# An embedding-bag kernel on eight cores: index block behind the third piece of rows, last table split like the others, final multiply that sums itself, VectorE copies the last sums but one

### What is the reference?

```python
def _mlp(x, w1, b1, w2, b2):
    h = jax.nn.relu(x @ w1.T + b1)
    return jax.nn.relu(h @ w2.T + b2)
# 2048 samples, 26 tables of 12500 rows x 64, bags of 50 rows
dense_x = _mlp(dense_features, d_w1, d_b1, d_w2, d_b2)              # 512 -> 512 -> 64
pooled = jax.vmap(lambda tbl, idx: jnp.take(tbl, idx, axis=0).sum(axis=1))(emb_tables, sparse_features)
emb_x = jnp.transpose(pooled, (1, 0, 2)).reshape(B, -1)
features = jnp.concatenate([dense_x, emb_x], axis=1)
logits = _mlp(features, o_w1, o_b1, o_w2, o_b2)                      # 1728 -> 512 -> 1
```

### What was edited?

- The index block of tables 2i and 2i+1 was asked for in the loop's odd iteration behind the fourth piece of the table before; it is now asked for in the even iteration ahead of that, behind the third piece of rows.
- The last table's fourth piece is rounded by ScalarE and split by VectorE like the other pieces, and multiplied full-wide.
- The sums of the last table but one are copied by VectorE, ahead of the last table's pieces, in place of ScalarE.
- The multiply at the end writes its sum through `accum_out`; the two `tensor_reduce` go.
- The low one-hots of the second round are made behind the first round's high ones and its weighting, not ahead of them.

```diff
--- before.py
+++ after.py
@@ -101,6 +101,7 @@
 GATHERS = GATHERED * UNITS
 IDX_LOADS = -(-NS // IDX_TABLES)
 COUNTED_STEPS = NS * CHUNKS
+SPLIT_PIECES = NS * SPLITS + 1
 STEPS = COUNTED_STEPS + LATE + ROW_BLOCKS + 1
 
 
@@ -117,6 +118,8 @@
 
 def split_piece(s):
 
+    if s == NS * SPLITS:
+        return NS * PIECES - 1
     return PIECES * (s // SPLITS) + s % SPLITS
 
 
@@ -360,13 +363,13 @@
                     load_piece(PIECES * t)
                 not_ahead_of(base_step + 1)
                 load_piece(PIECES * (t - 1) + SPLITS)
-                if t % IDX_TABLES == 1 and t > 1 and (t + 1) // IDX_TABLES < IDX_LOADS:
-                    load_idx((t + 1) // IDX_TABLES)
                 if t < NS:
                     not_ahead_of(base_step + 4)
                     load_piece(PIECES * t + 1)
                     not_ahead_of(base_step + 8)
                     load_piece(PIECES * t + 2)
+                if t % IDX_TABLES == 0 and t // IDX_TABLES + 1 < IDX_LOADS:
+                    load_idx(t // IDX_TABLES + 1)
                 if t == 2:
                     sp.wait_ge(first_hidden_added, 1)
                     sp.dma_start(w_ends[:, :], ow2_in).then_inc(last_w_loaded, 16)
@@ -376,7 +379,7 @@
                     weights += 1
             for n in range(weights, len(order)):
                 load_weights(n)
-            sp.wait_ge(final_step, 2 * UNITS + 1)
+            sp.wait_ge(final_step, UNITS + 1)
             sp.dma_start(out.rearrange("(k p) a -> k (p a)", p=P), y_rows[:, :]).then_inc(y_stored, 16)
             sp.wait_ge(y_stored, 16)
 
@@ -472,15 +475,16 @@
                 q, first = divmod(a * ROW_BLOCK, PIECE)
                 m = PIECES * t + q
                 split = SPLITS * t + q
-                if first == 0 and q < SPLITS:
+                if first == 0 and (q < SPLITS or t == NS - 1):
                     pe.wait_ge(piece_split, split + 1)
                 elif first == 0:
                     pe.wait_ge(piece_loaded[q], 16 * (t + 1))
                 for r in range(ROW_BLOCK):
                     row = a * ROW_BLOCK + r
-                    if q < SPLITS:
+                    if q < SPLITS or t == NS - 1:
                         mm = pe.matmul(acc[:, 0:NB], planes[:, split % RING, first + r, :, :].rearrange("p s d -> p (s d)").bitcast(F32R),
-                                       counted_row(t, a, r).bitcast(F32R), start=(row == 0), stop=False)
+                                       counted_row(t, a, r).bitcast(F32R), start=(row == 0),
+                                       stop=(row == LOW - 1))
                     else:
                         half = row % 2
                         mm = pe.matmul(acc[half * D:(half + 1) * D, 0:NB], raw[:, row, :], counted_row(t, a, r),
@@ -542,7 +546,7 @@
 
             def turn_y():
 
-                pe.wait_ge(final_step, 2 * UNITS)
+                pe.wait_ge(final_step, UNITS)
                 pe.wait_ge(ident_halved, 1)
                 pe.matmul(turned[0:UNITS, 0:P], y[:, :], ident[:, :], start=True, stop=True).then_inc(y_turned, 1)
 
@@ -639,7 +643,7 @@
 
             pieces = 0
             for i in range(COUNTED_STEPS):
-                while pieces < NS * SPLITS and piece_due(split_piece(pieces)) <= i + ACT_LEAD:
+                while pieces < SPLIT_PIECES and piece_due(split_piece(pieces)) <= i + ACT_LEAD:
                     if pieces % SPLITS not in DVE_ROUNDED:
                         round_piece(pieces)
                     pieces += 1
@@ -647,12 +651,12 @@
                 for o in range(5):
                     if i == (DENSE_FIRST + 2 * o if o < 4 else DENSE_LAST) + 2:
                         dense_layer(o)
-                if i % CHUNKS == LATE + ROW_BLOCKS and i >= CHUNKS:
+                if i % CHUNKS == LATE + ROW_BLOCKS and CHUNKS <= i < COUNTED_STEPS - 1:
                     copy_sums(i // CHUNKS - 1)
                 for g in range(GATHERS):
                     if i == unit_step(g) + TURN_STEP + 1:
                         copy_gathered(g)
-            for n in range(pieces, NS * SPLITS):
+            for n in range(pieces, SPLIT_PIECES):
                 if n % SPLITS not in DVE_ROUNDED:
                     round_piece(n)
             copy_sums(NS - 1)
@@ -741,28 +745,31 @@
 
                 if r >= HOTS:
                     dve.wait_ge(slot_filled, ROUND_CHUNKS * (r - HOTS + 1))
-                if r + 1 < NS * ROUNDS:
+                if 0 < r < NS * ROUNDS - 1:
                     low_one_hots(r + 1)
                 if ahead:
                     split_low(t + 1)
                 high_one_hots(r)
                 if not cast_round(r):
                     weight_second(r)
-                while pieces < NS * SPLITS and piece_due(split_piece(pieces)) < ROUND_CHUNKS * (r + 1):
+                if r == 0:
+                    low_one_hots(1)
+                while pieces < SPLIT_PIECES and piece_due(split_piece(pieces)) < ROUND_CHUNKS * (r + 1):
                     take_rest(pieces)
                     pieces += 1
-            for n in range(pieces, NS * SPLITS):
+            dve.wait_ge(rows_summed, ROW_BLOCKS * (NS - 1))
+            place_in_order = place_of["counted", NS - 2]
+            dve.wait_ge(hidden_added, place_in_order - W_RING + 1)
+            dve.tensor_copy(feat_t[:, place_in_order % W_RING, :], acc[:, 0:NB]).then_inc(sums_copied, 1)
+            for n in range(pieces, SPLIT_PIECES):
                 take_rest(n)
 
 
             dve.wait_ge(last_w_loaded, 16 * 2)
             for k in range(UNITS):
-                n = 2 * k
                 dve.wait_ge(hidden_ready, k + 1)
-                dve.scalar_tensor_tensor(weighted[:, k, :], hidden[k][:, :], 0.0, w_ends[:, :], ALU.max, ALU.mult) \
-                    .then_inc(final_step, 1)
-                dve.wait_ge(final_step, n + 1)
-                dve.tensor_reduce(y[:, k:k + 1], weighted[:, k, :], AXX, ALU.add).then_inc(final_step, 1)
+                dve.scalar_tensor_tensor(weighted[:, k, :], hidden[k][:, :], 0.0, w_ends[:, :], ALU.max, ALU.mult,
+                                         accum_out=y[:, k:k + 1]).then_inc(final_step, 1)
             dve.wait_ge(y_turned, 1)
             dve.tensor_scalar(y_rows[:, :], turned[0:UNITS, 0:P], ob2[0:UNITS, 0:1], 0.0, ALU.add, ALU.max) \
                 .then_inc(final_step, 1)
```

### What did one profiled run look like?

The page is one execution under the profiler, slowest core; times in us unless marked ns, Lnnn a source line. Parts: engine busy times, 40 slices in busy tenths (PEclk is TensorE's granted clock), DMA queues, the critical chain, the costliest instruction groups (busy, mean ns, idle before and its releaser), DMA issues.

```text
span 698.2 us, 15399 instructions; the slowest of 8 cores (686.0 to 698.2 us)
## 1 busy us (share of the span) xinstructions
PE 601.3 (86%) x5950; PEld 497.7 (71%) x5950; DVE 597.8 (86%) x374; ACT 587.5 (84%) x445; POOL 518.6 (74%) x303
## 2 busy tenths in 40 slices
PE   1879997898998997988799899889899889889987
PEld 1667876677777786786687777767867768768765
DVE  8899978988888897987997899799989898999923
ACT  3889996898897898989889799789889789999950
POOL 8888887877777986975777888698788698798000
PEclk9989998999998999999999899899999999999999
DMA  5276785776676667686677577587667587677620
GB/s 165 75 186 155 205 223 144 199 189 183 169 192 190 176 180 196 173 199 192 164 204 211 127 198 201 155 204 186 199 189 175 162 218 182 185 202 199 187 86 0
DMA packets 54936, 122.65 MB, mean 176 GB/s; under 512 B 31911, under 2 KB 33809, under 8 KB 54866
## 3 DMA queue, kind: packets, MB, share of 16 engines
q1 hardware_dynamic: 19410, 85.69, 39.9%
q0 software_dynamic: 33648, 34.28, 25.1%
q10 hardware_dynamic: 1808, 1.71, 0.9%
HBM read 94.04 MB, written 0.00 MB: 135 GB/s over the span
## 4 chain that ended last, share of the span: by engine, by line
PE 38%; issue 17%; DMA 14%; DVE 13%; ACT 13%; POOL 4%; SPq 0%; DVEq 0%; ACTq 0%; POOLq 0%
PE acc L482 17%; ACT counts L637 11%; PE slots L460 11%; DMA idx<-pair_idx 8%; PE acc L486 6%; DMA hot_low<-hot_low 6%; DVE hot_high L683 6%; PE hidden L528 4%; DVE hot_low L683 3%; POOL bag_part L423 3%; ACT planes L607 2%; DVE planes L713 1%; DVE planes L726 1%; POOL hot_low L432 1%; PE turned L513 1%
## 5 line engine op out<-in xcount | busy, mean ns | idle before, releaser
L637 ACT ACTIVATE counts<-slots 128x1568 fp32r<-128x1568 uint8 x384 | 544.0, 1495 | 81.8 <-PE slots L460 74.7
L423 POOL DMA_INDIRECT bag_part<-tables,bag_idx_sb x200 | 454.1, 2270 | 54.9 <-issue 53.2
L482 PE MATMUL acc<-counts,planes 128*128 128x256 f32 x2016 | 323.9, 303 | 8.7 <-DVE planes L726 6.4
L460 PE MATMUL slots<-hot_low,hot_high 115*128 115x98 bf16 x3072 | 217.5, 215 | 82.0 <-ACT counts L637 31.1
L482 PEld LDWEIGHTS acc<-counts,planes 128*128 128x128 f32 x2016 | 270.7, 198 | 12.1 <-issue 12.1
L460 PEld LDWEIGHTS slots<-hot_low,hot_high 115*128 115x128 bf16 x3072 | 164.6, 101 | 150.8 <-issue 139.2
L683 DVE TENSOR_TENSOR hot_high<-iota,high 114x4096 f16<-114x4096 uint16 x96 | 219.2, 2284 | 0.0
L683 DVE TENSOR_TENSOR hot_low<-iota,low 114x3136 f16<-114x3136 uint16 x96 | 171.6, 1789 | 29.7 <-PE slots L460 20.2
L726 DVE TENSOR_TENSOR planes<-raw,planes 128x1792 fp32r<-128x1792 f32 x72 | 145.8, 2025 | 22.7 <-ACT planes L607 17.7
L432 POOL DMA_DIRECT2D hot_low<-hot_low x88 | 78.6, 893 | 81.6 <-DVE hot_low L683 79.1
L486 PE MATMUL acc<-counts,raw 128*64 128x256 f32 x672 | 92.5, 386 | 0.0
(11 more groups left out here) (36 smaller groups left out, 52.3 us busy)
## 6 DMA issues: line engine op xcount, KB each, us to landing
raw<-tables SPq DMA_DIRECT2D x72, 896.0 KB
hot_low<-hot_low POOLq DMA_DIRECT2D x88, 306.2 KB
raw<-tables SPq DMA_DIRECT2D x24, 448.0 KB
w<-ow_counted SPq DMA_DIRECT2D x24, 256.0 KB
bag_part<-tables,bag_idx_sb POOLq DMA_INDIRECT x200
idx<-pair_idx SPq DMA_DIRECT2D x12, 114.0 KB
raw<-dw_t ACTq DMA_DIRECT2D x1, 1024.0 KB, 8.9
w<-dense_t ACTq DMA_DIRECT2D x1, 512.0 KB, 6.7
```

The lines of the kernel that those rows point to most:

```text
L423: pool.indirect_dma_start(bag_part[:, i, j * D:(j + 1) * D], None, all_rows, bass.IndirectOffsetOnAxis(ap=bag_idx[:, n:n + 1], axis=0), co ...
L460: last = pe.matmul(slots[:, step % SLOTS, i * STRIDE:i * STRIDE + LOW], hot_high[0:K1, r % HOTS, pair // 2, :, pair % 2], hot_low[0:K1, r ...
L482: mm = pe.matmul(acc[:, 0:NB], planes[:, split % RING, first + r, :, :].rearrange("p s d -> p (s d)").bitcast(F32R), counted_row(t, a, r). ...
L637: act.activation(stored(t, k).bitcast(F32R).rearrange("p a r (i s) -> p a r i s", s=2), src, ACT.Copy) \
```

### How fast was the old version?

| what | before |
|---|---|
| median of 3 runs (lowest to highest) | 705.19 us (698.97 to 709.57) |
| the profiled execution: its time, its span | 699.75 us, 698.2 us |
| spans of the 8 cores | 686.0 to 698.2 us |
| mean granted TensorE clock, core 7 (the slowest) | 0.965 of full speed |
| PE busy | 601.3 us (86%) |
| VectorE busy | 597.8 us (86%) |
| ScalarE busy | 587.5 us (84%) |
| GpSimd busy | 518.6 us (74%) |
| one low one-hots, mean | 1789 ns |
| full-wide matmuls of 7 rows late in the run | 1.07 us |

### Did it help?

Change in run time: -3.3%.

The kernel after takes 679.95 us (median; 673.3 to 682.13) against 702.2 us of the kernel before beside it: a ratio of 0.9665, 95% interval 0.962 to 0.9711, that is 20 to 27 us less. Times are medians of all executions, while the ratios compare only those in the faster of two states: in the slower one the cores of a die run some per cent longer, whatever the kernel. The spans of the eight cores went from 686.0 to 698.2 us down to 662.1 to 679.9 us in the profiled executions.

The account below looks back on a forecast made before the run. No engine alone was taken to bound the loop; the engines wait for each other. 18 + 3.5, about 21 us off 705.2, gave 684, stated as 686 us for a possibly lower clock; 8 times in 10 between 676 and 697.

Parts of the forecast that it names:

- Ten of eleven waits would go: In the loop, VectorE's waits for the index block: ten of eleven should go, holding about 25 us of 27.8.
- the eleventh wait: VectorE's remaining wait for an index block, about 2.5 us, which may belong to a block whose place stays.
- 0.6 to 0.8 of the stall is handed on: In the loop, VectorE's 25 us of block waits removed: 0.6 to 0.8 of it gained, 15 to 20 us.
- The end saves 3.0 us: After the loop: 1.1 us from the last table's matmuls, 1.6 from two reductions, some 0.3 from VectorE's copy.
- the last table's matmuls: At the end, 28 half-wide matmuls of 3.24 us become 14 full-wide ones of 2.1: 1.1 us less.
- the two reductions: At the end, two reductions of 0.69 us and their gaps of 0.1 go: 1.6 us less.
- the copy: At the end, VectorE's copy of the last sums but one saves some 0.3 us.
- 0.5 us at the start: At the start, later low one-hots let PE begin up to 1.8 us earlier, of which 0.5 was counted.
- A lower granted clock as the danger: Whole kernel: a denser PE may be granted a lower clock, so 686 us was forecast instead of 684.
- The other way to lose the gain: Loop: 9 us cast and one-hot waits replace the stall, lower clock cancels the tail's gain; 705 to 707 us (within 2%: 0.27).
- the term for the stall: In the loop, the gain from removing VectorE's waits for the index block: 15 to 20 us, summed as 18.
- the 3.5 us: Gains at the end and start, added to the stall's 18 us in the forecast sum.

### Why was the prediction right, and which terms were mis-sized?

**The main cause.** The gain is VectorE's wait for the index block, 22.9 us a core in the mean, which the earlier load takes away. With the load moved alone the kernel ran at 0.9637 of the time before (25 us less); with the rest of the change alone, at 0.998. With the load left in its place but a second buffer, so that the block had two more tables' time to land, it ran at 0.9677. And with the load moved, but 22.8 us of extra one-hots made where the waits had been, it ran at 0.9993: the time was that of before. So it is the stall of VectorE that costs, whether a late block or work of its own makes it.

**Ten of eleven waits would go: right, though the times behind it were not.** The wait fell to 0.3 us a core, the first block's. The prediction had the block asked for some two rounds before VectorE wants it, and by the change about one table earlier. In the traces of the slowest cores it was asked for 5.8 us before, less than one round (a table takes about 27.5 us, a quarter of it 6.9), and is now asked for 18.4 us before: 12.6 us earlier, less than half a table. That was enough, as the block's last packet now comes 4.6 to 7.9 us after it is asked for. The prediction also left 2.5 us to the eleventh wait; that one, of the first block, was 0.15 us, so the other ten held 27.6 us on the slowest core and not 25.

Why was the block late? Behind 1344 KB of rows in SyncE's queue its last packet came 7.9 us after it was asked for (mean of ten, 5.7 to 10.0), and 5.8 us was all the time it had. With the block asked for ahead of those rows it came after 3.1 us (2.2 to 4.5), and the kernel ran at 0.9684 of the time before. But that also asked for it 6 us earlier, so whether the late request or the rows ahead of it counts for more stays open; either remedy alone would have been enough by these numbers. The Trainium skill states in "DMA: Bandwidth & Descriptors" (Queues, rings and completion order) that each DMA engine consumes the descriptors of a ring in their order. The trace agrees: the packets of the two pieces began at 318.96 and 321.73 us and those of the block, the last of the three to be asked for, at 323.81.

**0.6 to 0.8 of the stall is handed on: too low.** The prediction took 15 to 20 us from 25 us of wait; measured were 25 us (22 to 29) for a wait of 23 us in the mean and 28 to 30 on the slowest cores, and the 22.8 us of extra one-hots gave 25 (21 to 29) back. The kernel's time is that of its slowest core, which waited longest, so the fairer measure is the mean span of the eight cores: over all executions used it fell from 691.8 to 668.1 us with the load moved alone, 23.7 us for 22.5 us of wait taken away, and with the 22.8 us of extra one-hots it was back at 691.7. The factor is about 1. The 0.6 was read from ScalarE's first wait behind one stall, 1.54 us of 2.66, but the trace of before has a second one 4 us later. ScalarE, core 7:

```profile
325.00 6.96 ACT L637 ACTIVATE counts<-slots 128x1568 fp32r<-128x1568 uint8 x5 [0.65 <-PE slots L460]
333.50 2.85 ACT L637 ACTIVATE counts<-slots 128x1568 fp32r<-128x1568 uint8 x2 [1.54 <-PE slots L460]
337.34 2.85 ACT L637 ACTIVATE counts<-slots 128x1568 fp32r<-128x1568 uint8 x2 [0.99 <-PE slots L460]
```

With the load moved alone both are gone, and the 0.65 us ahead of them stay. The same place on that kernel's slowest core, core 3:

```profile
313.76 12.45 ACT L637 ACTIVATE counts<-slots 128x1568 fp32r<-128x1568 uint8 x9 [0.64 <-PE slots L460]
```

1.54 and 0.99 are 2.53 of the 2.66 us. A stall reaches an engine behind buffers in parts, as each round comes late, and all the parts have to be added. In sum ScalarE waited 71.5 us a core for the slots before, 49.1 with the load moved alone and 73.3 with the extra one-hots put in. A second estimate, made after the result, was too low as well: over the eight cores of before, the span rises by 0.75 us with each us of wait.

**The end saves 3.0 us: right where the trace can be read.** The prediction had 1.1 for the last table's matmuls, 1.6 for the two reductions and 0.3 for the copy. From the last counted chunk to the end the kernel went from 26.3 to 23.3 us. On core 0, whose clock stayed at its full level there in both kernels, the matmuls of the last pieces gave 1.5 us of it (12.24 before, 10.74 after), the part behind them with the two reductions 1.3, and the earlier copy 0.2. On three of eight cores, and on two of the kernel before, a fall of the granted clock in this stretch cost 1.6 us. By the clock on the whole kernel, 3 us is too little to be told from nothing: 0.998, with 0.993 to 1.003.

**0.5 us at the start: nothing.** PE's first matmul came at 12.1 instead of 14.1 us, but VectorE, which sets the pace there, made the second round's high one-hots at 15.78 instead of 15.76 us, and by 43 us the two kernels stood level.

**A lower granted clock as the danger: it did not come, and the clock is not the cause either.** The prediction feared that a denser PE would be granted a lower clock. PE's busy share rose from 86 to 88%, and the mean clock rose too, from 0.976 to 0.983. In the kernel before, the clock did fall behind some of the waits. Stretches of the kernel before, core 7, behind the wait that ended at 106.27 us (busy time of PE, PEld, DVE, ACT, POOL, granted clock, DMA share, GB/s):

```profile
106.00:109.00 3.00, 0.69 (x6) 0.48 (x5) 2.73 (x4) 1.72 (x2) 0.24 (x1) 1.00 0.26 71
109.00:112.00 3.00, 0.96 (x9) 0.99 (x10) 2.90 (x3) 0.05 (x1) 2.73 (x2) 0.59 0.45 105
112.00:115.00 3.00, 3.00 (x20) 2.90 (x20) 3.00 (x2) 2.17 (x2) 2.73 (x2) 0.50 0.36 44
```

PE was busy 1.65 of 6 us, and then the clock stood at 0.50 of full speed, the 1.2 GHz level. The Trainium skill describes these two levels in "TensorE: Matmul & The Clock Gate" (Part 1: The HAM clock gate), the lower one as that of an idle array. The trace agrees on the levels, and here PE had been busy for 1.65 of the 6 us. But with the extra one-hots the mean clock was 0.986, that of the load moved alone, and the mean span was 692.0 us against 691.4 before. A higher clock with the same stall gave no time back.

**The other way to lose the gain: it hardly came.** The prediction's rival was that the cast of the second rows and the waits for one-hots take the stall's place. With the load moved alone PE's wait for the cast went from 10.0 us a core to 11.4, and its wait for the high one-hots fell from 19.1 to 6.0.

**Sum.** Forecast were 19 us off 705; measured 22 off 702, the ratio 0.9665, 20 to 27 us. The direction, the mechanism and the range held; the term for the stall was mis-sized by some 7 us, as the load moved alone shows. That the total came out near is in part luck: the 3.5 us that the prediction counted on top for the end and the start don't show in it, 0.9665 with them and 0.9637 without. What stays open is why the whole change isn't faster than the load moved alone (0.9665 against 0.9637), though its end is 3 us shorter. The intervals overlap, the mean spans of all executions are 668.9 and 668.1 us, and in the profiled executions the whole change waited more for the cast of the second rows, 15.8 against 11.4 us a core. With the second round's low one-hots back in their old place it ran at 0.9634 (0.955 to 0.972), which is too wide to say whether that order matters.

### What carries over to other kernels?

By this case: in a loop in which three engines are each busy for 84 to 86% of the time, take a repeated stall of one of them at its full length, and add all the later waits that it causes before you scale it down. A small transfer that an engine wants soon is asked for earlier, ahead of the large ones in its queue where that can be, or gets a second buffer; both gave the same 3.2% here. A stall of known size, made of the engine's own work where a wait has been taken away, tells what the wait cost apart from the transfer that caused it.

### What did the runs show of the hardware?

The last packet of a block of 114 KB came 7.9 us after it was asked for behind 1344 KB of its own queue (5.7 to 10.0), and 3.1 us after ahead of them (2.2 to 4.5). In the block looked at closely, which had no rows ahead of it, the first packet started 2.2 us after the request and the last ended 1.8 us later. A multiply that sums itself took 0.69 us, as the plain one did, and the read of its accumulator 0.08 us; the reduction that it replaces took 0.69. At the lower level of the granted clock seven full-wide matmuls took 1.83 us instead of 1.08. On that core PE had been busy for 1.15 of the 3 us from 655 to 658; on core 0 of the same execution, at the same point of the program, it was busy for 1.07 of the 3 us from 645 to 648, and the clock stayed at 1.00. With the mean clock at 0.986 and the extra one-hots the mean span was that of the kernel before at 0.976.
